# ALiBi attention: queries and keys of a group of heads from one product, their high and low rows put in place by small DMAs and a GpSimd copy

## The chip, the cores and the metric

One Trainium2 chip, of which the kernel uses one core. The metric is the time of one execution of the whole program in microseconds (us): the median of three runs. Before the change they are 1925.3, 1927.13 and 1927.97 us, so the median is 1927.13 us.

## The reference, cut to what matters

The program computes two pre-norm layers on 4 sequences of 512 tokens with 256 channels: latent attention and a mixture of 64 experts, then ALiBi attention and a capacity-limited mixture of 8 experts. The change lies in the ALiBi attention of the second layer, which has 16 heads of 16 channels:

```
qkv = x @ W_qkv                                   # x: 4 x 512 x 256
q, k, v = (to_heads(t) for t in split(qkv, 3))    # 16 heads of 16 channels
attn = q @ k.T / sqrt(16) + alibi_bias + causal_mask
y = softmax(attn) @ v
out = y (heads joined) @ W_o
```

Here `alibi_bias` is a slope per head times the distance between the two tokens. The result is added to x; a normalisation and the router of the next mixture follow, token by token.

## The kernel before, in words

`two_layers` runs four stages one after another, each with its own instruction streams for SP, GpSimd (POOL), TensorE (PE), ScalarE (ACT) and VectorE (DVE): `latent`, `experts`, `attend_and_route` (lines 1379 to 2026, the ALiBi attention, with the router woven in) and `capacity_experts`. Every engine works its stream in the order in which it is written, and engines meet only in semaphores. No planner orders anything here: the order is written out by hand.

**Groups, units, steps.** `attend_and_route` works in 16 groups (4 sequences of 4 groups), one group being 4 heads of one sequence. A group has 16 units: 4 query tiles of 128 tokens (taken in the order 3, 0, 2, 1) by 4 heads; tile q needs (q + 1) x 128 keys under the causal mask. A step is two units, so a group has 8 steps, called 0 to 7 below (`at` in the code). For each unit PE makes the scores into one of four PSUM banks, DVE adds the bias and takes the maximum (L1842), ACT takes the exponential (L1737), PE transposes the probabilities by blocks of 128 x 128 (L1580) into one of two PSUM banks, DVE (even units, L1850) or ACT (odd units, L1743) copies them back, and PE multiplies them with the values (`mixes`, L1597). PE makes the scores of four units at once (`scores`, L1569), always four units ahead: the scores of the first units of group G + 1 are issued in step 6 of group G. In step 2 the finished sums of the group before go through ACT (`copy_mixes`, L1749), are turned back by PE (`turn_back`, L1606) into PSUM bank 7 (`ps_qk`) and are divided by DVE (`norms`, L1858 and L1860).

**Queries and keys.** fp32 operands are split into a high part (rounded to the type that the fast product takes) and a low part (the rest). Four heads lie in four slots of 32 partitions; a head has 16 channels. For each group PE makes two products of 256 x 128 by 256 x 512 into bank 7 (`product`, L1545; each stands in the trace as four instructions): the queries in step 3 and the keys in step 4 of the group before. The weights `w_qk` hold every head twice, so rows 0 to 15 and rows 16 to 31 of a slot are the same. From the query product ACT makes `q_hi` (L1723) and DVE `q_lo` (L1822); from the key product ACT makes `k_masked` (L1729: the rounded keys in rows 16 to 31, zero in rows 0 to 15) and DVE `k_split` (L1828: high keys in rows 0 to 15, low keys in rows 16 to 31). So one product over 32 rows gives q_hi k_hi + q_hi k_lo and one over 16 rows q_lo k_hi. `keys_of` waits until `q_lo` has been made, since both products use bank 7.

**Side work.** From group 4 on, the sequence just finished is taken through the rest in the same steps (`side`): for sequence b in groups 4b + 4 to 4b + 6, called here the first, second and third side group, PE turns the outputs (L1616), multiplies with W_o (L1628), DVE adds (L1869), takes the statistics and normalises (L1874 to L1886, with a root on ACT, L1763), PE turns again (L1638), makes the router's logits (L1649) and counts the tokens of every expert (L1657, L1659), and DVE numbers the slots (L1966). All of this passes through bank 7 too. Groups 0 to 3, 7, 11 and 15 have no side work of this kind and are called plain. Then POOL sends the rows to DRAM by 8 indirect DMAs (`send_rows`, L1504). Sequence 3 is finished behind the last group.

**SP** loads the router's weights and the first expert's (L1477 to L1479) at the start of the stage and then stores x of each sequence (L1483).

Of the kernel before, what the change touches and what calls it, by code (L numbers as in the profile page):

```python
# [859 lines left out]
def experts(nc, x, ident, eps, psum, banks, comb_dram, xT1, v_all, w_out1, w_qk, lo_rows, ins):  # L860
# [5 lines left out]
    with ExitStack() as ctx:  # L866
# [64 lines left out]
        with nc.Block() as block:  # L931
            @block.sync
            def _(sp):
# [22 lines left out]
                sp.dma_start(w_qk[:, :, :, :, :], ins["w_qk"].rearrange("g a (c p) m -> p g a c m", p=P)).then_inc(out_loaded, 16)  # L956
# [422 lines left out]
def attend_and_route(nc, x, ident, eps, banks, xT, v_all, w_qk, lo_rows, w_out, weights, dispatched, out, ins):  # L1379
# [5 lines left out]
    with ExitStack() as ctx:  # L1385
# [9 lines left out]
        q_hi, q_lo = sb("q_hi", [P, 2, S], F32R), sb("q_lo", [P, 2, S], F32R)  # L1395
        k_masked, k_split = sb("k_masked", [P, S], F32R), sb("k_split", [P, 2, S], F32R)
# [31 lines left out]
        q_made, k_made, q_hi_out, k_masked_out = sem("q_made"), sem("k_made"), sem("q_hi_out"), sem("k_masked_out")  # L1428
        q_out, k_out = sem("q_out"), sem("k_out")
# [40 lines left out]

        def pair_tokens(b, h):
            return slice((b * QT + 2 * h) * P, (b * QT + 2 * h + 2) * P)

        with nc.Block() as block:
            @block.sync
            def _(sp):
# [10 lines left out]
            def _(pool):  # L1487
                def stage_values(G):
                    b, g = divmod(G, NG)
                    if G >= NG:  # L1490
# [3 lines left out]
                                     .rearrange("p q (j d) -> p q j d", j=HG)).then_inc(v_staged, 1)  # L1494

# [19 lines left out]
                pool.memset(v_now[:, :, :, :, :], 1.0).then_inc(padded, 1)  # L1515
                pool.wait_ge(padded, 1)
                for G in range(NG):
                    stage_values(G)
                pool.memset(ones[:, :], 1.0).then_inc(made, 1)
                pool.iota(expert_int[:, :], pattern=[[1, E1]], base=0, channel_multiplier=0).then_inc(made, 1)  # L1520
                pool.iota(token_int[:, :], pattern=[[P, NT]], base=0, channel_multiplier=1).then_inc(made, 1)
# [6 lines left out]
                for n, (w, hi, lo) in enumerate(weights):  # L1528
                    pool.wait_ge(first_hi, 2 * n + 2)
                    pool.tensor_tensor(lo[:, :, :], w[:, :, :], hi[:, :, :].bitcast(F32), ALU.subtract)  # L1530
                for G in range(NG, GROUPS):
                    stage_values(G)
                    if G in (NG + 6, 2 * NG + 6):
                        send_rows((G - 10) // NG)
                send_rows(2)
                send_rows(3)
                pool.wait_ge(sent, 16 * 2 * NT)

            @block.tensor
# [795 lines left out]
```

## Time and profile before

| | |
|---|---|
| runs | 1925.3, 1927.13, 1927.97 us, median 1927.13 |
| the profiled execution | 1929.56 us, its span 1927.8 us |
| mean granted TensorE clock | 0.945 |
| busy share of the span | PE 91%, PEld 75%, DVE 58%, ACT 46%, POOL 38% |
| the ALiBi stage, first product to the last group's `turn_back` | 1273.4 to 1612 us |

The profile is of one execution. PE is TensorE's products, PEld its weight loads. "Idle before" is the time in which an engine did nothing ahead of the instruction, with the instruction that released it behind the arrow. PEclk is the granted clock as a share of the full 2.4 GHz: 1.00 is the upper level and 0.50 the lower one, 1.2 GHz. A matmul's printed duration holds its way through the array, so the pace of PE is read from the distance between starts. "SPq" is a DMA issued by SP.

### The profile page before, as it was taken

The page shows a single profiled execution, that of the slowest core. Times are in us where ns is not written, and L with a number is a line of the kernel's source. Part 1 is how long each engine was busy: PE and PEld are TensorE (multiplying, and loading weights), DVE is VectorE, ACT ScalarE, POOL GpSimd, SP SyncE. Part 2 cuts the span into 40 slices and gives each one's busy share as a digit, 9 for nine tenths or more (in the row PEclk, how much of TensorE's full clock was granted, in tenths as well). Part 3 has the DMA queues.
Part 4 walks back from the last instruction along what each step waited for, and adds up shares of the span by engine and source line. Part 5 has one row for each costly group of instructions (what it writes and reads, how often), then busy time and mean ns, then how long its engine had stood idle before and what let it go on. Part 6 is the DMA issues. An engine that isn't in the chain of part 4 may idle for free. (4 is left out here: it accounts for less than half of the span.)

```text
span 1927.8 us, 31429 instructions
## 1 busy us (share of the span) xinstructions
PE 1755.5 (91%) x11478; PEld 1452.8 (75%) x11478; DVE 1112.3 (58%) x2739; ACT 888.5 (46%) x1868; POOL 734.4 (38%) x612
## 2 busy tenths in 40 slices
PE   6899999999999799999999999868988886699997
PEld 3678788788887688888888888745555554598987
DVE  3776677677777654444444444546766765344453
ACT  3666666666666232223222222227656664122221
POOL 2544544544554434434343444320110102155454
PEclk8899999999999799999999999979979997799999
DMA  6200000000000332222232221110000001334331
GB/s 177 83 1 2 1 1 2 2 1 2 2 2 1 103 99 77 78 80 86 85 85 85 85 85 61 34 44 2 12 12 24 24 12 42 100 102 105 92 101 22
DMA packets 87135, 97.16 MB, mean 50 GB/s; under 512 B 17727, under 2 KB 65216, under 8 KB 86984
## 3 DMA queue, kind: packets, MB, share of 16 engines
q1 hardware_dynamic: 72644, 83.26, 13.7%
q0 software_dynamic: 7296, 8.47, 2.2%
q10 hardware_dynamic: 7044, 3.43, 0.7%
q8 instruction: 93, 1.52, 0.3%
q14 instruction: 58, 0.48, 0.1%
HBM read 78.43 MB, written 17.47 MB: 50 GB/s over the span
## 5 line engine op out<-in xcount | busy, mean ns | idle before, releaser
L318 POOL TENSOR_TENSOR l_probs<-l_probs,l_inverses 128x512 f32<-128x512 f32 x256 | 260.7, 1040 | 294.6 <-DVE l_inverses L793 294.6
L1211 POOL TENSOR_TENSOR e_scaled<-e_gate,e_weight 128x512 f32<-128x512 f32 x132 | 170.7, 1294 | 344.7 <-ACT e_gate L1142 339.8
L1311 DVE TENSOR_TENSOR e_hidden<-psum,e_scaled 128x512 f32<-128x512 f32 x132 | 91.3, 691 | 317.9 <-POOL e_scaled L1211 317.7
L1142 ACT ACTIVATE e_gate<-psum 128x512 f32<-128x512 f32 x132 | 78.9, 598 | 401.7 <-PE psum L1023 401.7
L780 DVE TENSOR_REDUCE l_neg_max<-psum 128x2 f32<-128x1024 f32 x128 | 156.5, 1223 | 82.2 <-PE psum L478 81.7
L639 ACT ACTIVATE l_probs<-psum,l_neg_max 128x512 f32<-128x512 f32 x256 | 175.1, 698 | 1.4 <-DVE l_neg_max L780 1.3
L648 ACT CAST l_probsT_hi<-psum 128x512 fp32r<-128x512 f32 x256 | 139.4, 596 | 74.8 <-PE psum L486 74.6
L786 DVE TENSOR_TENSOR l_probsT_lo<-psum,l_probsT_hi 128x512 fp32r<-128x512 f32 x256 | 163.7, 675 | 11.5 <-ACT l_probsT_hi L648 11.3
L1023 PE MATMUL psum<-e_xT_hi,e_w_hi 128*128 128x512 f32 x528 | 166.6, 397 | 1.9 <-DVE e_hidden L1311 1.9
L1023 PE MATMUL psum<-e_xT_lo,e_w_hi 128*128 128x512 f32 x528 | 167.4, 398 | 0.0
L1023 PE MATMUL psum<-e_xT_hi,e_w_lo 128*128 128x512 f32 x528 | 165.8, 395 | 0.0
L1038 PE MATMUL psum<-e_w_hi,e_hidden_hi 128*128 128x256 f32 x528 | 153.0, 290 | 7.6 <-DVE e_hidden_lo L1315 7.6
L486 PE MATMUL psum<-ident,l_probs 128*128 128x128 f32 x1024 | 142.0, 280 | 12.7 <-POOL l_probs L318 12.4
L486 PEld LDWEIGHTS psum<-ident,l_probs 128*128 128x128 f32 x1024 | 122.7, 145 | 38.3 <-POOL l_probs L318 22.4
L1038 PE MATMUL psum<-e_w_hi,e_hidden_lo 128*128 128x256 f32 x528 | 150.0, 284 | 0.0
L1038 PE MATMUL psum<-e_w_lo,e_hidden_hi 128*128 128x256 f32 x528 | 149.8, 284 | 0.0
L500 PE MATMUL psum<-l_probsT_hi,l_c_parts 128*128 128x256 f32 x512 | 146.2, 306 | 0.2 <-DVE l_UT L804 0.2
L1737 ACT ACTIVATE a_probs<-a_probs,a_neg_max 128x512 f32<-128x512 f32 (+3 forms) x256 | 129.6, 555 | 26.5 <-DVE a_neg_max L1842 26.3
L1580 PE MATMUL psum<-ident,a_probs 128*128 128x128 f32 x640 | 109.7, 300 | 34.3 <-DVE a_probsT L1850 20.4
L1580 PEld LDWEIGHTS psum<-ident,a_probs 128*128 128x128 f32 x640 | 80.6, 153 | 72.5 <-ACT a_probs L1737 38.7
L1842 DVE CUSTOM_DVE_ANT_0 a_probs<-psum,a_biases 128x512 f32<-128x512 f32 (+3 forms) x256 | 115.8, 486 | 21.7 <-issue 17.5
L1315 DVE TENSOR_TENSOR e_hidden_lo<-e_hidden,e_hidden_hi 128x512 fp32r<-128x512 f32 x132 | 120.9, 916 | 0.1
(289 smaller groups left out, 4224.7 us busy)
## 6 DMA issues: line engine op xcount, KB each, us to landing
e_weight<-comb_dram SPq DMA_DIRECT2D x264, 128.0 KB, 2.9
w<-in_w SPq DMA_DIRECT2D x16, 1024.0 KB, 5.9
e_w_raw<-in_w_gu SPq DMA_DIRECT2D x33, 256.0 KB, 3.3
dispatched_dram<-l_UT SPq DMA_DIRECT2D x8, 650.0 KB, 6.4
rows<-dispatched_dram SPq DMA_DIRECT2D x8, 650.0 KB, 8.6
e_w_raw<-in_w_d SPq DMA_DIRECT2D x33, 128.0 KB, 3.4
x<-in_hidden SPq DMA_DIRECT2D x4, 512.0 KB, 4.9
l_w_o<-in_w_o ACTq DMA_DIRECT2D x1, 2048.0 KB, 14.1
```

Source lines behind the costliest of these rows:

```text
L318: pool.tensor_tensor(probs[:, q, :], probs[:, q, :], inverses[:, k % 4, i:i + 1].to_broadcast([P, S]), ALU.mult).then_inc(scaled, 1)
L486: m = pe.transpose(ps_t[i][:, c * P:(c + 1) * P], probs[:, 2 * (k % 2) + i, c * P:(c + 1) * P], ident[:, :])
L500: m = pe.matmul(to, c_parts[:, par, c, :], probsT_hi[:, i, c, :], start=(c == 0), stop=(c == QT - 1))
L639: m = act.activation(probs[:, q, :], ps_s[q], ACT.Exp, bias=neg_max[:, k % 4, i:i + 1], accum_out=sums[:, k % 4, i:i + 1])
L648: act.copy(probsT_hi[:, k % 2, :, i * P:(i + 1) * P], ps_t[i].rearrange("p (k n) -> p k n", k=QT)).then_inc(hi_done, 1)
L780: dve.tensor_reduce(neg_max[:, k % 4, :], two, AX.X, ALU.max, negate=True).then_inc(maxed, 1)
L786: dve.tensor_tensor(probsT_lo[:, k % 2, :, at], ps_t[i].rearrange("p (k n) -> p k n", k=QT), probsT_hi[:, k % 2, :, at].bitcast(F32), ALU. ...
L1023: m = pe.matmul(to, w[:, g % 2, p, at:at + P], xs[:, c, tokens(b)], start=(w is w_hi and xs is xT_hi and c == 0), stop=(w is w_lo and c == ...
L1038: m = pe.matmul(ps_o[b % 2][:, q * D:(q + 1) * D], hs[:, n % 4, q * P:(q + 1) * P], w[:, g % 2, p, GU:GU + D], start=(p == 0 and q % 2 == ...
L1211: pool.tensor_tensor(scaled[:, u, :], gate[:, u, :], weight[:, n % 4, :], ALU.mult).then_inc(scaled_done, 1)
L1580: m = pe.transpose(ps_t[n % 2][:, j * P:(j + 1) * P], probs[:, n % RING1, j * P:(j + 1) * P], ident[:, :])
L1737: act.activation(at, at, ACT.Exp, bias=neg_max[:, i:i + 1], scale=-1.0).then_inc(exped, 1)
```

## The change

The weights `w_qk` now hold, for each group and slot, the 16 query columns and then the 16 key columns of a head, so one product gives queries in rows 0 to 15 and keys in rows 16 to 31 (`queries_keys`, in step 0 of the group before instead of steps 3 and 4). ACT makes `high` from it with a scale per row (1/4 for queries, 1 for keys) and DVE makes `low`, also in step 0. POOL copies all of `low` to `keys_both` (`copy_low`). SP then copies the high keys of each slot to rows 0 to 15 of `keys_both` (4 DMAs of 16 rows of 2 KB), waits for them, and copies the high queries of each slot over the high keys in `high` (4 more). The scores of the group wait for these last four. `turn_back` waits for `low`, and the side work is moved to other steps: earlier by two or three, as bank 7 is free in steps 4 to 7. SP's stores and POOL's staging, sending and splitting are put in order with the new work.

```
     qkv = a["L1_attn_W_qkv"]
-    qk = qkv[:, 0:2 * D].reshape(D, 2, NG, HG, HD1).transpose(2, 1, 0, 3, 4)
-    out["w_qk"] = np.concatenate([qk, qk], -1).reshape(NG, 2, D, P)
+    out["w_qk"] = qkv[:, 0:2 * D].reshape(D, 2, NG, HG, HD1).transpose(2, 0, 3, 1, 4).reshape(NG, D, P)
...
+        def half_slot(t, G, j, h):
+            at = j * SLOT + h * HD1
+            return t[at:at + HD1, G % 2, :].bitcast(F32)
...   SP
-                for b in range(B):
-                    sp.wait_ge(x_added, 2 * b + 2)
-                    sp.dma_start(outv[:, token_tiles(b), :], x[:, token_tiles(b), :]).then_inc(x_stored, 16)
+                for G in range(GROUPS):
+                    sp.wait_ge(high_out, G + 1)
+                    sp.wait_ge(low_copied, G + 1)
+                    for j in range(HG):
+                        sp.dma_start(half_slot(keys_both, G, j, 0), half_slot(high, G, j, 1)).then_inc(keys_moved, 16)
+                    sp.wait_ge(keys_moved, 16 * HG * (G + 1))
+                    for j in range(HG):
+                        sp.dma_start(half_slot(high, G, j, 1), half_slot(high, G, j, 0)).then_inc(queries_moved, 16)
+                    if G % NG == 2 and G > NG:
+                        b = G // NG - 1
+                        sp.wait_ge(x_added, 2 * b + 2)
+                        sp.dma_start(outv[:, token_tiles(b), :], x[:, token_tiles(b), :]).then_inc(x_stored, 16)
...   GpSimd
+                def copy_low(G):
+                    pool.wait_ge(low_out, G + 1)
+                    if G >= 2:
+                        pool.wait_ge(scored, (G - 1) * GU)
+                    pool.tensor_copy(keys_both[:, G % 2, :], low[:, G % 2, :].bitcast(F32)).then_inc(low_copied, 1)
...
+                for G in range(GROUPS):
+                    if G + 1 < GROUPS:
+                        copy_low(G + 1)
+                    if G >= 1 and G + NG - 1 < GROUPS:
+                        stage_values(G + NG - 1)
+                    if G in (1, 3):
+                        w, hi, lo = weights[G // 2]
+                        pool.wait_ge(first_hi, G + 1)
+                        pool.tensor_tensor(lo[:, :, :], w[:, :, :], hi[:, :, :].bitcast(F32), ALU.subtract)
+                    if G >= NG and G % NG == 2:
+                        send_rows(G // NG - 1)
+                send_rows(B - 1)
...   TensorE
                     G = k // GU
                     if k % GU == 0:
-                        pe.wait_ge(k_out, G + 1)
+                        pe.wait_ge(queries_moved, 16 * HG * (G + 1))
...
-                    if at == 2 and G > 0:
+                    if at == 0 and G + 1 < GROUPS:
                         b = G // NG - 1
+                        if G >= 2:
+                            pe.wait_ge(normed, G - 1)
                         if b >= 0 and G % NG == 1:
                             pe.wait_ge(x_added, 2 * b + 2)
...
+                        queries_keys(G + 1)
+                    if at == 2 and G > 0:
+                        pe.wait_ge(low_out, min(G + 2, GROUPS))
                         turn_back(G - 1)
-                    if at == 3 and G + 1 < GROUPS:
-                        queries(G + 1)
-                    if at == 4 and G + 1 < GROUPS:
-                        keys_of(G + 1)
-                    if at == 6 and G >= NG and G + 1 < GROUPS:
-                        pe.wait_ge(k_out, G + 2)
+                    if at == 4 and G >= NG:
+                        pe.wait_ge(normed, G)
...   ScalarE, in step 0
+                def highs(G):
+                    act.wait_ge(qk_made, G + 1)
+                    act.mul(high[:, G % 2, :], ps_qk, row_scale[:, 0:1]).then_inc(high_out, 1)
...   VectorE, in step 0
+                def lows(G):
+                    dve.wait_ge(high_out, G + 1)
+                    dve.scalar_tensor_tensor(low[:, G % 2, :], ps_qk, row_scale[:, 0:1], high[:, G % 2, :].bitcast(F32),
+                                             ALU.mult, ALU.subtract).then_inc(low_out, 1)
...   VectorE, at the start
                 for h in range(H1):
+                    if h == HG:
+                        lows(0)
                     dve.tensor_scalar(biases[:, h, :], distance[:, :], float(slopes[h]), None, ALU.mult).then_inc(biased, 1)
```

Of the side work, as (side group, step) counted from 0: PE turns the outputs in (0, 4) and (0, 5) instead of (0, 6) and (0, 7), multiplies with W_o in (0, 6) and (0, 7) instead of (1, 0) and (1, 1), turns the rows in (1, 4) and (1, 5) instead of (1, 6) and (1, 7), makes the logits in (1, 6) instead of (2, 0) and counts in (2, 4) instead of (2, 7). DVE takes the statistics in (1, 1), normalises in (1, 3), numbers in (2, 1) and fills the rest of the routing into (2, 2) to (2, 5), before in (2, 3) to (3, 0); the root on ACT moves from (1, 4) to (1, 2).

## Rows read from the trace of the kernel before

**Rows 1.** Page, part 1: busy us (share of the span) and instructions of each engine.

```profile
PE 1755.5 (91%) x11478; PEld 1452.8 (75%) x11478; DVE 1112.3 (58%) x2739; ACT 888.5 (46%) x1868; POOL 734.4 (38%) x612
```

**Rows 2.** Stretch: length; busy of PE, PEld, DVE, ACT, POOL (instructions); clock; DMA share; GB/s.

```profile
1332.00:1352.00 20.00, 17.93 (x200) 11.29 (x199) 14.11 (x70) 15.45 (x36) 1.51 (x1) 1.00 0.01 2
```

**Rows 3.** Timeline of PE in one plain group: start, us, what, idle before.

```profile
1336.16 1.98 PE L1545 MATMUL psum<-xT,w_qk 128*128 128x512 f32 x4
1337.99 0.82 PE L1580 MATMUL psum<-ident,a_probs 128*128 128x128 f32 x6
...
1339.56 1.98 PE L1545 MATMUL psum<-xT,w_qk 128*128 128x512 f32 x4 [0.32 <-DVE a_q_lo L1822]
...
1343.60 0.63 PE L1580 MATMUL psum<-ident,a_probs 128*128 128x128 f32 x4 [1.05 <-DVE a_probsT L1850]
1344.31 0.51 PE L1569 MATMUL psum<-a_k_split,a_q_hi 32*128 32x512 f32 x4
...
1348.70 1.25 PE L1580 MATMUL psum<-ident,a_probs 128*128 128x128 f32 x8
...
1353.34 1.98 PE L1545 MATMUL psum<-xT,w_qk 128*128 128x512 f32 x4
```

**Rows 4.** Timeline of ACT and DVE in and behind the same group.

```profile
1341.58 0.69 ACT L1729 ACTIVATE a_k_masked<-psum,lo_rows 128x512 fp32r<-128x512 f32 x1 [1.43 <-PE psum L1545]
...
1342.91 0.55 DVE L1850 COPY a_probsT<-psum 128x384 f32<-128x384 f32 x1
...
1348.62 0.57 ACT L1743 COPY a_probsT<-psum 128x512 f32<-128x512 f32 x1
...
1349.37 0.69 DVE L1850 COPY a_probsT<-psum 128x512 f32<-128x512 f32 x1 [0.22 <-PE psum L1580]
...
1356.00 0.69 DVE L1822 SCALAR_TENSOR_TENSOR a_q_lo<-psum,a_q_hi 128x512 fp32r<-128x512 f32 x1 [1.54 <-ACT a_q_hi L1723]
```

**Rows 5.** Timeline of PE: the first and the last of the 15 query products in step 3.

```profile
1301.30 2.52 PE L1545 MATMUL psum<-xT,w_qk 128*128 128x512 f32 x4
...
1583.70 1.98 PE L1545 MATMUL psum<-xT,w_qk 128*128 128x512 f32 x4
```

**Rows 6.** Line L296, ns min/median/max, on POOL; timeline of POOL, one send of eight.

```profile
L296 POOL CAST l_cq_ones<-l_cq x4: 602/604/607, 27.3 to 408.4; 64x512 fp32r<-64x512 f32 x4
...
1602.47 0.98 POOL L1504 DMA_INDIRECT dispatched_dram<-a_rows,a_send  x1 [0.30 <-issue]
```

**Rows 7.** Timeline of SP: two copies inside the core's memory, a store.

```profile
324.88 0.50 SPq L238 DMA_DIRECT2D l_q_low<-l_kb_hi  x1
325.42 0.59 SPq L238 DMA_DIRECT2D l_q_low<-l_kb_lo  x1
...
1619.22 0.37 SPq L1483 DMA_DIRECT2D out<-x  x1
```

**Rows 8.** DMA issues by line: count, KB each, median us from issue to landing.

```profile
l_q_low<-l_kb_lo SPq DMA_DIRECT2D x64, 2.0 KB, 1.7
...
e_w_raw<-in_w_d SPq DMA_DIRECT2D x33, 128.0 KB, 3.4
```

**Rows 9.** Timeline of the start of the stage.

```profile
1275.39 8.00 DVE L2007 TENSOR_SCALAR a_biases<-a_distance 128x512 f32<-128x512 f32 x16 [3.07 <-POOL a_distance L1512]
...
1284.04 3.78 PE L1545 MATMUL psum<-xT,w_qk 128*128 128x512 f32 x4 [8.71 <-DVE a_q_lo L1822]
...
1289.33 0.80 PE L1569 MATMUL psum<-a_k_split,a_q_hi 32*128 32x512 f32 x4 [1.50 <-DVE a_k_split L1828]
```

**Rows 10.** PE by stretch of 1 us: us, busy (instructions), granted clock, DMA share, GB/s.

```profile
1281.00:1282.00 1.00, 0.00 (x0) 0.50 0.45 151
...
1427.00:1428.00 1.00, 0.24 (x7) 1.00 0.00 0
...
1429.00:1430.00 1.00, 1.00 (x21) 0.50 0.00 0
...
1435.00:1436.00 1.00, 1.00 (x17) 0.73 0.06 16
```

More of the change, by code:

```diff
@@ L1394, in attend_and_route @@
         biases = sb("biases", [P, H1, S])
-        q_hi, q_lo = sb("q_hi", [P, 2, S], F32R), sb("q_lo", [P, 2, S], F32R)
-        k_masked, k_split = sb("k_masked", [P, S], F32R), sb("k_split", [P, 2, S], F32R)
+        high, low, keys_both = (sb(n, [P, 2, S], F32R) for n in ("high", "low", "keys_both"))
+        row_scale = sb("row_scale", [P, 1])
         v_now = sb("v_now", [P, NG, QT, HG, SLOT])
@@ L1515, in _ @@
                 pool.memset(v_now[:, :, :, :, :], 1.0).then_inc(padded, 1)
+                pool.memset(ones[:, :], 1.0).then_inc(made, 1)
+                pool.iota(expert_int[:, :], pattern=[[1, E1]], base=0, channel_multiplier=0).then_inc(made, 1)
+                pool.iota(token_int[:, :], pattern=[[P, NT]], base=0, channel_multiplier=1).then_inc(made, 1)
+                copy_low(0)
                 pool.wait_ge(padded, 1)
@@ L1527, in _ @@
                 pool.wait_ge(made, 6)
[L1528 to L1536, printed above, removed]
+                for G in range(GROUPS):
[10 more added lines that the diff above has]
+                send_rows(B - 1)
                 pool.wait_ge(sent, 16 * 2 * NT)
@@ L1565, in scores @@
                     q = tile(k) * P
-                    for qs, r0 in ((q_hi, SLOT), (q_lo, HD1)):
+                    for qs, r0 in ((high, SLOT), (low, HD1)):
                         for n in range(k, k + HG):
@@ L1569, in scores @@
                             m = pe.matmul(ps_s[n % 4][:, 0:keys(n)], qs[r:r + r0, G % 2, q:q + P],
-                                          k_split[r:r + r0, G % 2, 0:keys(n)],
+                                          keys_both[r:r + r0, G % 2, 0:keys(n)],
                                           start=(r0 == SLOT), stop=(r0 == HD1))
@@ L1781, in step @@
                     copy(n + 1)
-                    if at == 3 and G + 1 < GROUPS:
-                        queries_high(G + 1)
-                    if at == 4 and G + 1 < GROUPS:
-                        keys_masked(G + 1)
+                    if at == 0 and G + 1 < GROUPS:
+                        highs(G + 1)
                     if G < NG and at == 6:
@@ L1789, in side @@
                 def side(b, at):
-                    if at == (0, 6):
+                    if at == (0, 4):
                         copy_y(b, 0, ps_qk)
-                    if at == (0, 7):
+                    if at == (0, 5):
                         copy_y(b, 1, ps_qk)
+                    if at == (1, 2):
+                        root(b)
                     if at == (1, 4):
-                        root(b)
-                    if at == (1, 6):
                         copy_x(b, 0, ps_qk)
-                    if at == (1, 7):
+                    if at == (1, 5):
                         copy_x(b, 1, ps_qk)
-                    if at == (2, 2):
+                    if at == (2, 0):
                         exps_of_gates(b)
-                queries_high(0)
-                keys_masked(0)
+                act.wait_ge(row_scaled, 1)
+                highs(0)
                 exps(0)
```

101 lines of the change are left out of this document (37 added, 64 removed).

## The prediction

> **What bounds the kernel now.** The page comes first: PE is busy 91% of the span, no other engine over 58% [rows 1], so PE's time is what a change must free. Then the stage: in a plain stretch of 20 us PE is busy 17.93 us, ACT 15.45 and DVE 14.11, at the upper clock [rows 2]. PE leads, but ACT follows closely: a shorter PE soon waits for ACT and DVE. Third, PE's timeline over one plain group, from the query product at 1336.16 to the next at 1353.34, 17.18 us [rows 3]. What follows a product starts 1.83 us after it (1337.99 less 1336.16). Three waits are to be seen: 0.32 us before the key product, for `q_lo`; 1.05 us at 1343.60; and some 0.4 us before step 0, which stays. The 1.05 us come from the key product itself: ACT idles 1.43 us for it before `k_masked` at 1341.58, and DVE copies probabilities at 1342.91 only after `k_split` [rows 4], while PE waits for that copy. The 15 products of step 3 start from 1301.30 to 1583.70 [rows 5], 20.2 us apart on average: groups with side work take some 3 to 10 us more than the plain 17.2.
>
> **The change, part by part, in a plain group.** *Removed from PE.* One product of two, 1.83 us, the wait of 0.32 and the wait of 1.05: 3.20 us [rows 3]. The other product only moves from step 3 to step 0. On ACT and DVE one operation each goes (0.69 us for `k_masked` [rows 4]).
>
> *New waits on PE.* I walk the new group from the end of its product, t = 0. Before, step 0's transposes and scores ended at 1348.70; the product now follows them. ACT has finished its last copy at 1349.19 (1348.62 + 0.57 [rows 4]) and then stands still until the product ends, about 1.5 us, since `highs` is queued ahead of the next exponentials. `high` runs from 0.2 to 0.9 and `low` from 0.9 to 1.6, both 0.69 as their nearest kin [rows 4]. DVE's copy of unit 2, before the change at 1349.37, stands behind `low`: 1.6 to 2.3. PE has by then done step 1 (8 transposes and the products with the values, 1.8 us) and waits some 0.6 us in step 2 for the PSUM bank. Steps 3 to 6 used to hide ACT and DVE under two products. Without these, PE waits about 0.3 us for unit 6's copy, 0.2 for the maxima before the scores of step 4, and 0.5 in all for copies and exponentials in steps 5 and 6: some 1.0 us. New waits: 1.6 us, bounded by 0 (ACT and DVE keep up as they do in steps 1 to 3) and 3.2 (the loop is ACT's, nothing gained). I take 1.6, by the walk. Net gain: 3.20 - 1.6 = 1.6 us, so a plain group takes 15.6 us.
>
> *The chain to the scores.* The scores of the next group in step 6 must wait for all eight DMAs. PE without waits takes 4.64 us for steps 1 to 3 (1348.70 to 1353.34) and 3.14 for steps 4 to 6 (1336.16 to 1344.31, 8.15 us, less two products and the two waits) [rows 3], so the cover is 7.8 us plus 1.6 of new waits, 9.4 us. The chain: `low` ends at 1.6; POOL's copy, not in the trace at this size, takes 0.6 like its casts of 64x512 [rows 6], with 0.1 to wake: 2.3. SP issues four copies; two copies in succession start 0.54 us apart, a store occupies the queue 0.37 us [rows 7]. A copy of 2 KB lands 1.7 us after issue [rows 8]. The new ones have 32 KB in 16 rows, so at the low end a hop is 3 x 0.37 + 1.7 = 2.8 us, at the high end each lands like the loads of 128 KB, 3 x 0.59 + 3.4 = 5.2. I take 3 x 0.54 + 1.7 = 3.3, as rows of 2 KB on the same path are nearest. Two hops and 0.2 us to wake SP twice and PE: 2.3 + 6.6 + 0.2 = 9.1 us (8.1 to 12.9). It fits under 9.4, with 0.3 us to spare: hidden, but barely; whatever exceeds 9.4 is waited for in each plain group, and the transposes, `mixes` and side work of steps 6 and 7 are queued behind. On the page "DMA: Bandwidth & Descriptors" of the Trainium skill, section "Anatomy of one DMA", the fixed cost of a DMA is about 2.0 us. The landing of 1.7 us [rows 8] is a little below it; with 2.0 the two hops would be 0.6 us longer, 0.3 over the cover, and the sum below would lose some 2 us.
>
> *The other waits.* `turn_back` waits for `low`, ready at 1.6, and is reached after 3: nothing. The wait for `normed` in step 4 is for a DVE operation of step 2: nothing. POOL also sends rows: 8 sends at 1.28 us (0.98 + 0.30 [rows 6]) are 10.2 us, started near step 5 of the third side group. They reach some 3.4 us past the next product's end, so that `copy_low` of groups 7 and 11 starts at 3.4 instead of 1.7: their chain ends at 10.8, 1.4 late, and 0.2 us of their gain is left. SP's store of 512 KB is queued behind the eight copies of its group and costs SP 0.37 us: nothing. The staging of values on POOL is three groups ahead: nothing.
>
> *Side groups.* PE's side work is unchanged and only sits elsewhere. In the first (outputs turned, W_o) and the second (root, router) I take the same 1.6 us: there the new waits are partly filled with side work, and the chain has 1 us and more extra cover. In the third, DVE's routing (some 5.5 us) is squeezed into five steps that also hold the maxima; I take 0.8 us (-1 to 1.6).
>
> *The start.* Now the scores of group 0 begin at 1289.33, after 16 biases (8.0 us from 1275.39), `q_lo` and a key product that takes 3.78 us at the lower clock [rows 9]. After the change `low` stands behind four biases (1275.39 + 2.0 + 0.7 = 1278.1), POOL's copy ends near 1279, but the first DMAs lie behind the two weight loads, which keep the DMA engines at 0.45 even in 1281 to 1282 [rows 10]. They land near 1282.5, the second hop at 1285.8: scores 3.4 us earlier. As PE is at the lower clock there, the moved product costs 2 us more in group 0, and its removed one was at the upper; I take 2.5 us (0 to 4).
>
> **Sum.** Groups 0 to 3: 4 x 1.6 = 6.4. Groups 7 and 11: 2 x 0.2 = 0.4. Three first and three second side groups: 6 x 1.6 = 9.6. Three third ones: 2.4. Start: 2.5. Group 15 makes no product. Total 21.3 us. The profiled execution of 1929.56 us (span 1927.8, 1.8 us around it) would take 1908.3; it is 2.4 us over the median of the runs, 1927.13, so the median becomes 1905.8 us.
>
> **The rivals.** *PE gains in full* (0.08). The 1.6 us of new waits don't come: 14 groups gain 3.2 us, with the start 47 us, 1880. For it: PE is the busiest engine [rows 2]. Against: ACT must stand still for the product in its queue, as it does now [rows 4].
>
> *ACT and DVE take it all* (0.13). The new waits are 3.2 us; only the start is left: 1925. For it: ACT is at 15.45 of 20 us [rows 2], and of 17.2 us busy some 13.3 a group. Against: it loses one operation.
>
> *The DMA chain sets the pace* (0.11), the rival on the slow side. At the high end, 12.9 us, the scores come 3.5 us late in the six plain groups, 2.5 in three first side groups (two turnings of 0.5 us as extra cover) and 2 in three third ones: 34.5 us less the 20 that the rest gains, so 13 us slower, 1940. It decides from a chain of about 11.2 us, a hop of 4.3: then 1.8 us in 12 groups eat the gain. For it: two hops in series for each group, in a queue with others. Against: 64 copies on the same path with a median of 1.7 us [rows 8].
>
> *The clock falls* (0.11). In the third side group a stretch in which PE was busy 0.24 of 1 us was followed by the lower level, 1.2 GHz, from 1429 to within 1435 to 1436 [rows 10], about 7 us, which at half pace costs at most 3.5 us. Plain groups stay at the upper level although they wait 1.05 us once [rows 2, 3]; after the change the waits are more but shorter (0.6 at most). One fall in each of 11 groups that are plain or first side groups or nearly so would cost 38 us: 17 us slower, 1944. The page "TensorE: Matmul & The Clock Gate" of the Trainium skill, in "A second HAM failure mode", tells of just such frequent small idles between groups of matmuls that make the clock swing; in the plain groups here the trace shows none so far, and by that rule the 1944 would be the forecast.
>
> **How the numbers follow.** The forecast has 0.57: 1905.8 us, by itself 1894 to 1916 (waits of 0.9 to 2.3 us a group, chain up to 10 us). Faster or slower by 0.2%, 3.9 us, is what can be told from no change: faster is below 1923.3, slower above 1931.0. Faster: the forecast, the full gain, half of "ACT takes it all" (0.06) and the short end of the chain rival (0.02): 0.73. Same: the rest of these two, 0.09. Slower: most of the chain and the clock, 0.18. The range from 1888 to 1933 leaves out the full gain and the long ends of the slow rivals, 0.2.
>
> **What would show it.** Right: L1545 with half its instructions; a plain group of 15 to 16 us; waits of PE after L1580 spread over steps 2 to 6; the DMA landing at 1.7 to 2 us; no wait of L1569 for a DMA, or a few tenths. Wrong: PE waiting at L1569 for `high` or `keys_both` by more than 1 us (the chain); a granted clock below 1.00 in groups 1 to 3 (the clock); plain groups of 14 us (no new waits) or of 17 (ACT). The start is right if the first scores come near 12.5 us after the first product instead of 16.

## The result and the profile after

The changed kernel takes 1914.47 us (median, 1912.01 to 1919.26), the kernel before 1927.33 beside it: 0.994 of the time, 95% interval 0.9923 to 0.9957, some 13 us faster. The forecast was 1905.8 with a range of 1888 to 1933: the sign is right, two fifths of the forecast gain are missing, and the gain comes from other places than the forecast said.

The page of the changed kernel, part 1, against [rows 1]:

```profile
PE 1736.9 (91%) x11414; PEld 1448.1 (76%) x11414; DVE 1103.0 (58%) x2724; ACT 881.3 (46%) x1852; POOL 744.5 (39%) x628
```

PE has 64 instructions less (the products are halved), yet its share of the span is the same. PE's busy time fell by 18.6 us and the span of this execution by 10.3. The whole ALiBi stage of the changed kernel, from the first product to the last turning back (length; busy of PE, PEld, DVE, ACT, POOL with instructions; clock; DMA share; GB/s):

```profile
1278.70:1599.20 320.50, 265.95 (x2713) 180.10 (x2713) 222.50 (x1116) 207.81 (x446) 55.33 (x72) 0.87 0.13 36
```

The stage took 338.6 us before, at a mean clock of 0.90; now 320.5 at 0.87. It is 18.1 us shorter, although the mean clock is lower in this profile (a second profile, below, has 0.91 at nearly the same length). What TensorE waits for (total us, times, longest):

```profile
PE psum L1590 <- DMA a_high<-a_high: 24.9, 10, 12.4
PE psum L1601 <- DVE a_probsT L1857: 23.5, 33, 1.9
```

The first row is new: it is the wait for the high rows that the forecast had at "none, or a few tenths"; 12.4 us of it lie ahead of the first scores, where TensorE waited before too [rows 9]. Where it comes from, on the timelines of groups 1 and 2 of the changed kernel (start, us, what, idle before):

```profile
1301.61 0.69 ACT L1744 ACTIVATE a_high<-psum,a_row_scale 128x512 fp32r<-128x512 f32 x1 [3.09 <-PE psum L1575]
1302.33 0.75 DVE L1835 SCALAR_TENSOR_TENSOR a_low<-psum,a_row_scale,a_high 128x512 fp32r<-128x512 f32 x1 [3.26 <-ACT a_high L1744]
1303.22 0.61 POOL L1519 CAST a_keys_both<-a_low 128x512 fp32r<-128x512 f32 x1 [14.66 <-DVE a_low L1835]
1303.91 2.40 SPq L1492 DMA_DIRECT2D a_keys_both<-a_high  x4
1307.68 2.40 SPq L1495 DMA_DIRECT2D a_high<-a_high  x4
1311.47 0.50 PE L1590 MATMUL psum<-a_keys_both,a_high 32*128 32x512 f32 x4 [1.33 <-DMA a_high<-a_high]
...
1319.90 2.40 SPq L1492 DMA_DIRECT2D a_keys_both<-a_high  x4
1323.68 2.41 SPq L1495 DMA_DIRECT2D a_high<-a_high  x4
1328.60 0.80 PE L1590 MATMUL psum<-a_keys_both,a_high 32*128 32x512 f32 x4 [1.96 <-DMA a_high<-a_high]
```

Read it as a chain. In group 1 the high rows start at 1301.61, the first hop is issued at 1303.91, the second at 1307.68, and the scores start at 1311.47, 9.86 us after the high rows. Each hop is 3.8 us: four issues of 0.60 and a landing. TensorE had been ready 1.33 us before. In group 2 the second hop takes 4.92 us (1323.68 to 1328.60). What the clock does behind that wait:

```profile
1322.00:1326.00 4.00, 3.63 (x58) 2.35 (x46) 3.84 (x22) 3.45 (x10) 0.00 (x0) 1.00 0.17 37
1326.00:1330.00 4.00, 1.99 (x13) 0.95 (x12) 0.78 (x5) 2.10 (x5) 1.82 (x1) 0.76 0.08 18
1330.00:1334.00 4.00, 4.00 (x36) 3.03 (x35) 3.35 (x13) 2.92 (x5) 2.73 (x1) 0.50 0.01 2
1334.00:1338.00 4.00, 4.00 (x38) 2.55 (x36) 1.04 (x8) 1.74 (x4) 0.00 (x0) 0.89 0.00 0
```

The third number from the end is the granted clock: 1.00, then 0.76, then 0.50, which is 1.2 in place of 2.4 GHz. A PE that is "busy" for 4.00 of 4 us at 0.50 does about half the work: a product stands at 3.78 us at the lower level [rows 9] and at 1.98 at the upper [rows 3].

Where the 18.1 us lie, cut at the start of each group's turning back in step 2 (us, before less after; the forecast's terms beside them):

| stretch | measured | forecast |
|---|---|---|
| first product to step 2 of group 4 (start, plain groups 0 to 3) | 95.3 - 94.7 = 0.6 | 2.5 + 6.4 |
| the three first side groups (from 4, 8, 12) | 4.3 | 4.8 |
| the three second side groups (from 5, 9, 13) | 7.0 + 5.0 + 2.4 = 14.5 | 4.8 |
| the three third side groups (from 6, 10, 14) | 4.5 | 2.4 |
| groups 7 and 11 | -5.8 | 0.4 |

The plain groups, on which the forecast spent most of its words, gained next to nothing. The second side groups gained three times their term. Both hold in the second profile too (0.2 us lost up to step 2 of group 4, 13.1 gained in the second side groups); the rows below them do not keep their size there (third side groups 12.0, groups 7 and 11 -9.9). These two findings are what the experiments are for.

### The profile page after: what moved, and what is told of

Same layout as the page of the kernel before. It is cut to its first block and busy times, and to the rows that moved or that the text cites. A ratio compares the mean times of both kernels' runs of the same rounds, so it can differ in the third digit from the quotient of the medians.

```text
span 1917.5 us, 31445 instructions
## 1 busy us (share of the span) xinstructions
PE 1736.9 (91%) x11414; PEld 1448.1 (76%) x11414; DVE 1103.0 (58%) x2724; ACT 881.3 (46%) x1852; POOL 744.5 (39%) x628
## 5 line engine op out<-in xcount | busy, mean ns | idle before, releaser
L486 PE MATMUL psum<-ident,l_probs 128*128 128x128 f32 x1024 | 142.6, 281 | 12.5 <-POOL l_probs L318 12.1
L1601 PE MATMUL psum<-ident,a_probs 128*128 128x128 f32 x640 | 114.9, 312 | 28.5 <-DVE a_probsT L1857 23.5
```

Source lines behind the costliest of these rows:

```text
L486: m = pe.transpose(ps_t[i][:, c * P:(c + 1) * P], probs[:, 2 * (k % 2) + i, c * P:(c + 1) * P], ident[:, :])
L1601: m = pe.transpose(ps_t[n % 2][:, j * P:(j + 1) * P], probs[:, n % RING1, j * P:(j + 1) * P], ident[:, :])
```

## The experiments

Each time is a median with its ratio to the kernel before on the same chip and the 95% interval of that ratio. The medians of the kernel before differ by up to 3 us between the chips, so differences of that size between two rows tell nothing.

| kernel | us | ratio to before | ALiBi stage, us |
|---|---|---|---|
| before | 1924 to 1927 | 1 | 338.6 |
| changed | 1914.5 | 0.994 (0.9923 to 0.9957) | 320.5 |
| changed, again | 1914.4 | 0.9939 (0.9915 to 0.9963) | 319.7 |
| no DMA hops | 1885.9 | 0.9802 (0.9784 to 0.982) | 292.0 |
| one DMA a hop | 1884.7 | 0.9788 (0.9768 to 0.9809) | 292.5 |
| late root | 1928.9 | 1.002 (1.0001 to 1.0039) | 341.6 |
| one DMA a hop, late root | 1899.9 | 0.9874 (0.9847 to 0.99) | 308.0 |
| before, early root | 1920.9 | 0.9971 (0.9958 to 0.9984) | 328.1 |
| filled waits | 1909.1 | 0.9918 (0.9899 to 0.9937) | 312.2 |
| four DMAs, alternating rows | 1901.8 | 0.9874 (0.9859 to 0.989) | 309.7 |
| 32 rows in the low product | 1908.8 | 0.991 (0.9881 to 0.9938) | 312.8 |
| one DMA a hop, other queue order | 1883.8 | 0.9785 (0.977 to 0.9799) | 288.7 |

**The changed kernel again.**

> The changed kernel as it is, profiled once more. It tells how much of a difference between two profiles is drift. Theory 1 (the chain of the two DMA hops paces the plain groups, and the clock falls where TensorE waits for it): the same groups wait and the same stretches lose clock, the ALiBi stage is 320 us within 3, and the time 1914.5 within 0.2%. Theory 2 (ScalarE's and VectorE's own loop paces the plain groups): the same stage length, but the waits for the DMAs move from group to group. In both, the 5.3 us by which the stages ahead of ALiBi ended later in the first profile of the changed kernel do not come back in full if they are drift.

The time and the stage came out as expected; the stretches that lose clock did not all come back, as group 6 below shows. The stages ahead drift: the first product of ALiBi starts anywhere from 1271 to 1279 us in the profiles of all these kernels, which share those stages. So the stage's own length, not the span, is compared between profiles. The same groups wait: 1.3, 2.2, 2.0, 0.8 and 0.8 us in groups 1 to 5, then 4.8 in group 8 and 4.5 in group 12 (2.3 and 2.9 in the first profile). The clock behaves otherwise. Group 6 in the first profile and in the second (TensorE's longest wait on the timeline, then the whole group as a stretch):

```profile
1415.70 0.84 PE L1601 MATMUL psum<-ident,a_probs 128*128 128x128 f32 x6 [1.90 <-DVE a_probsT L1857]
1411.75:1432.53 20.78, 18.03 (x169) 12.21 (x165) 15.19 (x84) 11.92 (x27) 8.70 (x11) 0.75 0.19 59
...
1415.84 0.85 PE L1601 MATMUL psum<-ident,a_probs 128*128 128x128 f32 x6 [1.90 <-DVE a_probsT L1857]
1411.88:1429.96 18.08, 13.94 (x168) 9.21 (x165) 14.95 (x84) 11.65 (x27) 6.65 (x8) 1.00 0.18 54
```

The same kernel has the same wait of 1.90 us in the same place; in one profile the clock falls to 0.50 right behind it (a mean of 0.75 in the group, 2.7 us more), in the other it stays at 1.00.

**Without the hops.** SP's eight DMAs a group go, and TensorE waits for GpSimd's copy instead. This kernel leaves out the placing of the high rows, so its scores are not those of the reference:

```
-  for j in range(HG): sp.dma_start(half_slot(keys_both, G, j, 0), half_slot(high, G, j, 1))...
-  sp.wait_ge(keys_moved, 16 * HG * (G + 1))
-  for j in range(HG): sp.dma_start(half_slot(high, G, j, 1), half_slot(high, G, j, 0))...
-  pe.wait_ge(queries_moved, 16 * HG * (G + 1))
+  pe.wait_ge(low_copied, G + 1)
```

> Both DMA hops are left out: the scores read whatever stands in the other rows of the high keys and queries, and wait only for GpSimd's copy of the low ones. So what is left out is the placing of the high rows, and the time is that of the rest. Theory 1: the waits of TensorE for the high rows (24.9 us on the matmul side, 12.4 of it before the first scores) go, the start shrinks by 3 to 7 us, the plain groups by 1 to 1.5 us each, and the falls of the clock in groups 1, 7 and 11 go too: 20 to 25 us less than the changed kernel, about 1890 to 1895 us. Theory 2: only the start and a little more, 3 to 5 us less, about 1910 us.

28.6 us less, more than theory 1 said and far from theory 2. Of the waits at the scores only one is left, at the start:

```profile
PE psum L1585 <- POOL a_keys_both L1514: 4.7, 1, 4.7
```

A plain group (step 2 of group 1 to step 2 of group 2 and on) takes 15.11, 15.12 and 15.17 us, where the changed kernel has 19.16, 17.52 and 15.95 and the kernel before 17.18. The second of the three, from one turning back to the next without the hops:

```profile
1322.98 0.66 PE L1622 MATMUL psum<-ident,a_yT 128*128 128x128 f32 x4
...
1338.10 0.66 PE L1622 MATMUL psum<-ident,a_yT 128*128 128x128 f32 x4
```

So ScalarE and VectorE do not hold a plain group at 17. Their claim is 1.1 us: the net gain of a clean plain group is 17.18 - 15.1 = 2.1 us of the 3.20 that went. The changed kernel shows the same two short waits as this one, 0.81 in step 2 and 0.24 in step 4:

```profile
1319.89 0.42 PE L1601 MATMUL psum<-ident,a_probs 128*128 128x128 f32 x2 [0.81 <-DVE a_probsT L1857]
...
1322.93 0.30 PE L1601 MATMUL psum<-ident,a_probs 128*128 128x128 f32 x1 [0.24 <-DVE a_probsT L1857]
```

**One DMA a hop.** If high and low channels stand in alternate rows, one DMA with a step of two rows moves all four heads:

```
-  for j in range(HG):
-      sp.dma_start(half_slot(keys_both, G, j, 0), half_slot(high, G, j, 1)).then_inc(keys_moved, 16)
+  sp.dma_start(every_second(keys_both, G, 0), every_second(high, G, 1)).then_inc(keys_moved, 16)
   # every_second(t, G, h): t[h:P:2, G % 2, :]; the second hop likewise
-  for qs, r0 in ((high, SLOT), (low, HD1)):     # the low product reads 16 rows
+  for qs in (high, low):                        # both read the slot's 32 rows
-  .transpose(2, 0, 3, 1, 4)                     # order of w_qk's columns
+  .transpose(2, 0, 3, 4, 1)
```

> Rows of high and low channels stand alternately, so that each hop is one DMA of 64 rows in place of four; the scores, the low copy and the rest are as in the changed kernel. Theory 1: a hop falls from 3.8 us to 2.1 to 2.5 (one issue of 0.6 and the landing), the chain from product to scores from 10 or 11 us to about 7, below the 8.7 to 9.2 us that TensorE has other work; the waits for the high rows go in the plain groups: 15 to 20 us less than the changed kernel, about 1895 to 1900 us. Theory 2: 2 to 4 us less, from the start alone, about 1911 us. If one DMA of four times the rows takes as long as four, about 1914.

29.8 us less, and this kernel computes everything: it beats both kernels. The hops on SP's timeline of group 2:

```profile
1314.64 0.47 SPq L1490 DMA_DIRECT2D a_keys_both<-a_high  x1
1316.57 0.47 SPq L1492 DMA_DIRECT2D a_high<-a_high  x1
```

A hop is 1.93 us in place of 3.78, although it moves the same bytes, and the second is issued 4.15 us after the high rows start, in place of 6.01. TensorE's waits for it are 10.8 us in 3 (9.0 at the start); plain groups take 15.09, 15.09 and 15.15. With the hops at half their length the kernel is where it is with no hops at all. The expected gain was too small by 10 us. The waits for the high rows fell by 14.1 us, from 24.9; the rest goes with the clock and, as the control below shows, in part with the new order of the rows.

**The waits filled.** Two products that nobody reads are put ahead of the wait in three groups:

```
   if k % GU == 0:
+      if G in (2, 8, 12):
+          pe.wait_ge(low_out, G + 1)
+          for c in range(DC): pe.matmul(ps_qk, w_qk[:, 0, c, :], xT[:, c, 0:S], start=True, stop=True)
       pe.wait_ge(queries_moved, 16 * HG * (G + 1))
```

> The changed kernel with two products of queries and keys more, whose results nobody reads, put into TensorE's wait for the high rows ahead of the first scores of groups 2, 8 and 12: 2 us of work each at the full clock, in waits of 2.0 to 2.2, 2.3 to 4.8 and 2.9 to 4.5 us. The chain of the DMAs is as long as before. Theory 1 (half of what such a wait costs is the clock that falls behind it): no fall of the granted clock behind the wait of group 2, less of one behind the others; the interval from group 1 to group 2 falls from 19.2 us to 17.1 to 17.5, and 4 to 9 us go in all, about 1906 to 1910 us. Rival (the lower clock is hidden, the waits alone cost): the same time within 1 us, or up to 1.5 us more.

5 us less by the medians; the intervals overlap, so the total is weak evidence. The trace is not. The interval from group 1 to group 2 fell from 19.16 and 19.31 us to 16.87, a little below the band expected, the one from group 11 to 12 from 21.84 and 20.50 to 18.20, and the one from group 7 to 8 is 18.14 where the two profiles had 18.28 and 23.72. PE by stretch in the filled kernel, where the fall was:

```profile
1324.00:1328.00 4.00, 3.49 (x45) 2.10 (x44) 2.81 (x14) 2.25 (x5) 3.74 (x1) 1.00 0.01 2
1328.00:1332.00 4.00, 4.00 (x39) 2.35 (x37) 1.86 (x10) 2.69 (x7) 0.82 (x1) 1.00 0.00 0
```

The chain is nearly as long as before (the scores start 10.7 us after the high rows, where the two profiles had 10.9 and 11.1), more work was added, and yet the group is 2.3 us shorter (19.16 less 16.87), with the clock at 1.00 throughout. Of the 4.1 us by which this group was longer than with short hops, some 2.0 thus went with the fall of the clock, 0.3 are the shorter chain, and the other 1.8 are the rest of the wait.

**The root put back.** In the changed kernel the statistics, the root and the normalising return to their old places, later in the second side group (slot 1). The turnings of the rows return with them, and the logits, which need them, go one step later. In outline, as (slot, step):

```
   # ScalarE, VectorE and TensorE, places in slot 1:
-  statistics (1, 1), root (1, 2), normalise (1, 3), turn_x (1, 4) and (1, 5), route (1, 6)
+  statistics (1, 3), root (1, 4), normalise (1, 5), turn_x (1, 6) and (1, 7), route (1, 7)
```

> The changed kernel with the statistics, the root and what follows from them put back to the places in the order that they had before: statistics at part 3 of slot 1, root at part 4, normalising at part 5, turns at parts 6 and 7. Only the side groups are touched. Theory 1 (the gain of 5 to 7 us in groups 5 and 9 is the early root, which spares a stall of TensorE and the fall of the clock behind it): 10 to 14 us more than the changed kernel, about 1926 us, with the granted clock below 1.00 again behind the root. Rival (the gain there is the key product that went): at most 3 us more, about 1916 us.

14.4 us more: theory 1, just above its range. The second side groups take 25.91, 25.79 and 25.80 us; before they took 25.63, 25.47 and 22.92, with early root 18.59, 20.48 and 20.48. **Without the move of the root and what follows it the change gains nothing**: 1.002 of the time before, interval 1.0001 to 1.0039.

**The same with one DMA a hop**, so that hardly any wait for the high rows is mixed in:

> The kernel with one DMA a hop, with the statistics, the root and what follows from them at the places of the kernel before. Theory 1 (the root between two tables' loads stalls TensorE late in the slot and the clock falls behind it, whatever the chain of DMAs does): the three second side groups take 23 to 26 us in place of 18.6, 13 to 20 us more than with one DMA alone, 1898 to 1905 us. Rival (the long groups of the late root need the waits for the high rows as well): at most 4 us more, 1884 to 1889 us.

15.2 us more than with one DMA and the early root, second side groups of 25.90, 25.64 and 22.21 us. The two effects add: the place of the root and what follows it is worth 14.4 us with four DMAs a hop and 15.2 with one, the hops 29.8 with the early root and 29.0 with the late one. This kernel behind step 2 of group 5, ScalarE and PE on the timeline:

```profile
1378.57 1.28 ACT L1774 ACT_TABLE_LOAD   x1
1379.86 0.30 ACT L1774 ACTIVATE a_std<-a_meanvar,eps 128x4 f32<-128x4 f32 x1
1380.18 1.28 ACT L1748 ACT_TABLE_LOAD   x1
...
1379.70 0.85 PE L1598 MATMUL psum<-ident,a_probs 128*128 128x128 f32 x6 [1.62 <-DVE a_probsT L1853]
1382.03 0.69 PE L1598 MATMUL psum<-ident,a_probs 128*128 128x128 f32 x2 [1.00 <-ACT a_probs L1748]
```

The same group by stretch:

```profile
1376.00:1380.00 4.00, 2.11 (x37) 1.46 (x26) 4.00 (x22) 3.44 (x7) 0.00 (x0) 1.00 0.49 164
1380.00:1384.00 4.00, 2.83 (x21) 1.55 (x23) 3.32 (x15) 3.89 (x8) 0.00 (x0) 0.58 0.00 0
1384.00:1388.00 4.00, 4.00 (x42) 2.78 (x35) 2.98 (x13) 2.08 (x4) 0.00 (x0) 0.57 0.02 4
1388.00:1392.00 4.00, 3.23 (x25) 3.02 (x24) 0.72 (x6) 1.81 (x3) 0.00 (x0) 0.86 0.00 0
1392.00:1396.00 4.00, 4.00 (x16) 2.26 (x15) 1.24 (x8) 0.58 (x1) 0.00 (x0) 0.50 0.00 0
```

And with the early root (one DMA a hop) by stretch:

```profile
1380.00:1384.00 4.00, 2.27 (x40) 1.64 (x40) 3.93 (x24) 3.96 (x7) 0.40 (x1) 1.00 0.50 165
1384.00:1388.00 4.00, 3.88 (x45) 2.73 (x43) 3.69 (x18) 3.51 (x9) 0.00 (x0) 1.00 0.00 0
1388.00:1392.00 4.00, 4.00 (x57) 3.36 (x50) 2.97 (x13) 3.03 (x7) 0.00 (x0) 1.00 0.01 4
1392.00:1396.00 4.00, 4.00 (x41) 2.59 (x39) 2.14 (x15) 2.57 (x7) 0.00 (x0) 1.00 0.00 0
```

Both have the two table loads of 1.28 us. TensorE's waits in the group differ by 1.8 us only (4.3 against 2.5), the group by 7.3. The rest goes with the clock: late, the loads' stall is followed by 16 us at a mean of 0.50 to 0.86 in each stretch, in which the side work's products run as well (the fall comes ahead of them, at 1380 us, where the first of them starts at 1384.63); early, the clock never leaves 1.00 in this group (in the third second side group of the same kernel its mean is 0.83). Why the early stall (PE busy 2.27 of 4 us) leaves the clock alone and the late one (2.11, then 2.83) does not, these runs do not tell.

**The early root alone, in the kernel before.**

```
-  statistics (1, 3), root (1, 4), normalise (1, 5)
+  statistics (1, 1), root (1, 2), normalise (1, 3)
```

> The kernel before, with one thing of the change alone: the statistics, the root and the normalising at parts 1, 2 and 3 of slot 1. The queries and keys are still two products. Theory 1 (the second side groups gained 7 us each from the root's place alone, by a stall of TensorE and the lower clock behind it that go): the three second side groups fall from 25.5 us to 19 to 21, so 14 to 20 us less than before, about 1907 to 1913 us, nearly the whole gain of the change. Rival (the gain there needs the second product to go as well): at most 4 us less, about 1921 to 1927 us.

4.6 us less, just past the rival's bound and far from theory 1: the second side groups take 21.99, 23.57 and 23.57 us where they took 25.63, 25.47 and 22.92. In the first of them the kernel before waits long behind the loads, and the clock falls there (PE's wait on the timeline, then below the stretch behind it):

```profile
1400.73 0.44 PE L1580 MATMUL psum<-ident,a_probs 128*128 128x128 f32 x2 [2.87 <-ACT a_probs L1737]
```

```profile
1401.00:1404.00 3.00, 2.58 (x15) 1.47 (x14) 0.99 (x3) 1.61 (x5) 0.00 (x0) 0.57 0.02 5
1404.00:1407.00 3.00, 3.00 (x33) 2.22 (x32) 2.41 (x12) 2.08 (x4) 0.00 (x0) 0.50 0.00 0
```

With the root early that wait is gone, but the clock falls all the same, later in the group:

```profile
1403.00:1406.00 3.00, 2.99 (x31) 2.66 (x30) 1.37 (x9) 2.77 (x6) 0.00 (x0) 1.00 0.00 0
1406.00:1409.00 3.00, 3.00 (x27) 2.10 (x25) 1.80 (x13) 0.89 (x2) 0.00 (x0) 0.52 0.01 3
1409.00:1412.00 3.00, 3.00 (x49) 2.18 (x48) 2.27 (x12) 2.43 (x8) 0.41 (x1) 0.91 0.02 5
```

So the gain in these groups needs both the move and the second product's going: 14.5 us in the three together with both, 4.9 with the root's move alone, -3.5 with one product and the late root. One thing is mixed in: here only the statistics, the root and the normalising move, while in the changed kernel the turnings and the logits move as well. What these two are worth by themselves was not tested. What brings this fall about, with no stall just ahead of it, stays open.

**A control for the number of DMAs.** Alternating rows as in the kernel with one DMA a hop, but four DMAs of 16 rows again:

```
+  for j in range(HG): sp.dma_start(every_second(keys_both, G, j, 0), every_second(high, G, j, 1))...
```

> A control for the kernel with one DMA a hop: rows of high and low channels stand alternately as there, and the scores read 32 rows in both products as there, but each hop is four DMAs of 16 rows again. Theory 1 (the number of DMAs in a chain, by their issue one after the other, makes the difference): the hop is 3.8 us again, the chain 10 to 11 us, TensorE waits 24 to 30 us in all for the high rows, and the time is 1912 to 1918 us. Rival (the new order of the rows or the 32 rows of the low product do it): 1884 to 1890 us.

1901.8: neither. Against one DMA a hop the number of DMAs is worth 17 us; 12.7 of the 29.8 us came with the order of the rows and what hangs on it. By itself the order need not be worth anything: the kernel without hops has the old order and is as fast as one DMA a hop with the new. The wait rows hardly tell the two apart:

```profile
PE psum L1589 <- DMA a_high<-a_high: 25.4, 9, 12.1
```

Hops are 3.66 us instead of 3.78, TensorE's waits in groups 1 to 5 are 1.1, 1.8, 1.3, 0.6 and 0.8, a little shorter than the changed kernel's, and several groups with no such wait are 1 to 2 us shorter. Two causes were left: the low product of 32 rows, or the shorter hop.

**32 rows in the low product**, the rows as in the changed kernel:

```
-  for qs, r0 in ((high, SLOT), (low, HD1)):     # qs[r:r + r0, ...], keys_both[r:r + r0, ...]
+  for qs in (high, low):                        # qs[r:r + SLOT, ...], keys_both[r:r + SLOT, ...]
```

> The changed kernel, where only the low product of the scores reads 32 rows of each slot in place of 16 (the rows more hold the products of low queries' and low keys' channels, a term too small to see). The kernel with four DMAs a hop and alternating rows came out at 1901.8 us where 1912 to 1918 was expected; two things set it apart from the changed kernel, this one and the order of the rows, by which its hops are 0.1 us shorter. Theory A (the 32 rows of the low product make the difference, by the matmuls or by the granted clock): 1900 to 1906 us. Theory B (the shorter hops do, made larger by the clock that falls less often behind the waits): 1912 to 1917 us, with hops of 3.8 us and the same falls of the clock.

1908.8, between the two theories again, and its interval (0.9881 to 0.9938) overlaps that of the changed kernel (0.9915 to 0.9963). How the 12.7 us split between the 32 rows and the 0.1 us of the hop is open.

**The queues in another order.** One DMA a hop; the first expert's loads go behind group 0's copies on SP, and GpSimd's sending one group later:

```
   sp: [group 0's two hops], then dma_start(w1), dma_start(w2)
   pool: copy_low(G + 1); send_rows(...) at G % NG == 3 instead of 2
```

> One DMA a hop, and two things more in the order of the queues: the loads of the first expert's weights go on SP's queue behind the copies of group 0 instead of ahead of them, and GpSimd sends the rows of a batch one group later, behind the low copy. Theory 1: the 9.0 us that TensorE still waits at the start and the 1.8 us in two later waits for the high rows shrink to about 6 and 0: 3 to 6 us less than with one DMA alone, 1879 to 1882 us. Rival (other work, the four biases on VectorE above all, ends last at the start, and the later waits are covered): within 1.5 us of 1884.7. If the later sending delays the experts' rows, slower than that.

1883.8 against 1884.7: the rival's side, no gain that can be told (the ALiBi stage is 3.8 us shorter in the one profile of each, so a small gain is not excluded). The scores do start earlier, 10.7 us after the first product in place of 11.0, and the waits in groups 8 and 12 are gone. At the start VectorE is busy with the biases until 1284.25, after the scores have started at 1283.80, and then waits 0.90 us for the scores; so still earlier scores could save no more than that 0.9 us:

```profile
1278.85 5.40 DVE L2013 TENSOR_SCALAR a_biases<-a_distance 128x512 f32<-128x512 f32 x12
1285.15 0.06 DVE L1845 MEMSET a_carrier<- 1x1 f32 x1 [0.90 <-PE psum L1588]
```

## Why the prediction was right in sign and short in size

- **"Removed from PE", 3.20 us a plain group: right.** The products are halved, and a plain group without the hops falls by 2.1 us, which is 3.20 less the two waits of 0.81 and 0.24.
- **"New waits on PE", 1.6 us: too high by 0.5.** The walk found the wait in step 2 (0.6 forecast, 0.81 measured); the waits of steps 5 and 6 (0.5) did not come. Clean groups are 15.1 us, not 15.6.
- **"The chain to the scores", 9.1 us under a cover of 9.4: the term that failed.** From the product's end the chain is 2.4 to 2.5 to the issue (2.3 forecast), and two hops of 3.8 (3.3 forecast, in a band of 2.8 to 5.2): 10.0 us in groups 1 and 4, and 11.1 in group 2, where the second hop took 4.9. The issues are 0.60 apart, not 0.54 [rows 7], and the landing is 1.9 us, not the 1.7 of the copies of 2 KB [rows 8]:

```profile
a_keys_both<-a_high SPq DMA_DIRECT2D x64, 32.0 KB, 1.9
```

  The cover is 8.7 to 9.3 us, since the waits of steps 5 and 6 that were counted in it did not come. So 0.3 us to spare became 0.7 to 2 us late. A sum that ends "hidden, but barely" had no right to cost it at nothing. By the 2.0 us of "Anatomy of one DMA" on the page "DMA: Bandwidth & Descriptors" of the Trainium skill, a figure fitted there to DMAs that GpSimd issues, the chain would have been 0.3 over its cover; the 1.9 us measured here, for copies that SP issues, are nearer to that than to the row used.
- **"The clock falls", a rival at 0.11 and priced at one fall in each of 11 groups: it came in part, through the chain.** It was kept apart from the rival of the chain, but the wait and the fall come together: in group 2 they cost some 2 us each. Of the 28.5 us by which the ALiBi stage without hops is shorter, 5.4 lie ahead of step 2 of group 1. Of the other 23.1 us the waits for the high rows are 11.2; the remaining 12 go with the clock, as far as the traces tell. In the second profile of the changed kernel the same sum has 16.6 us of waits and 6 of the rest, so the split is rough. The page "TensorE: Matmul & The Clock Gate" of the Trainium skill, in "A second HAM failure mode", tells of a clock that swings by small idles between groups of matmuls. This trace agrees in that the fall went when the idle of group 2 was filled with work; but the clean groups with their waits of 0.81 and 0.24 us stay at 1.00, so 1944 us did not come.
- **"The other waits", groups 7 and 11, 0.2 us of gain each: too high.** GpSimd's sending made the low copy late as forecast (forecast 1.7 us; measured 1.6 and 1.2 in one profile, 3.9 and 3.5 in the other: the cast starts 3.1 and 2.7, or 5.5 and 5.1, after the high rows in place of 1.5), but on top of a chain that was already late, with the fall of the clock behind it: 5.8 us lost, 9.9 in the second profile.
- **"Side groups", 1.6 us for the second ones: mis-sized by a factor of three, to the other side.** The forecast had PE's side work "only sits elsewhere" and priced the move at nothing. With one product the place of the root and what follows it is worth 14 to 15 us; alone in the kernel before, the root's is worth 4.6. The trace of before held the sign: a wait of 2.87 us behind the table loads and a clock of 0.57 and 0.50 behind it (shown above), which the forecast did not price.
- **"The start", 2.5 us: measured 1.7.** The first scores came 14.3 us after the first product, not 12.5, because four biases took 3.15 us in place of 2.0 and the hops 7.6 in place of 6.8. Shorter hops bring more: with one DMA a hop the scores start 11.0 us after the first product and step 2 of group 1 comes 4.8 us sooner than in the changed kernel. Beyond that there is little: with no hops the scores start at 6.7, yet step 2 comes only 0.6 us sooner again, as the maxima wait for the biases.

Two errors of opposite sign, the chain and the clock against the root, left a total inside the range. That is luck; the sum itself was not right.

## What to carry to other kernels

Cost a chain of small DMAs by issues times their pitch plus a landing for each hop, and when it fits under its cover by less than its own uncertainty, shorten it: one DMA over rows with a step took half the time of four with the same bytes. Price a new wait of TensorE by the wait and by the clock behind it, looked up in the stretches behind waits of like length in the trace, and as a range, since the same wait of 1.90 us had a fall behind it in one profile and none in the other. When a change also moves work from one place to another, try each without the other: here the change without the move gained nothing and the root's move without the change 4.6 us, where both together gained 13.

## What the runs showed of the hardware

- A copy inside the core's memory of 64 rows and 128 KB landed as fast as one of 16 rows and 32 KB: a hop of 1.93 us in all, where the small one takes 1.9 to land behind four issues of 0.60.
- Some hops take 4.3 to 5.1 us instead of 3.8; the second ones of groups 2 and 5 and the first of group 3 do so in both profiles of the changed kernel, the first ones of groups 7, 10 and 12 only in one. In the second hop of group 2 and in the first hop of group 3 the instruction queue q8 moved a packet beside the copies; in four hops of usual length (both of group 1, the first of group 2, the second of group 3) it moved none. Its rows in the second hop of group 2 (DMA queues of the changed kernel: packets, MB, share of 16 engines):

```profile
q1 hardware_dynamic: 128, 0.13, 10.9%
q8 instruction: 1, 0.02, 1.6%
q14 instruction: 1, 0.01, 0.6%
```

  That fetching instructions lengthens the hop is argued from this, not shown.
- TensorE's clock fell to 1.2 GHz for stretches also where no long wait stood just ahead (the kernel before with the early root, 1406 us: the last wait there is 0.78 us, 7 us ahead), and did not always fall behind the same wait (1.90 us in group 6 of the changed kernel). Two kernels whose hops differ by 0.1 us, with 32 rows in both low products, are 7.0 us apart (1901.8 and 1908.8, their intervals just overlapping). As the traces read, small shifts of the waits can change where the clock falls, and so the time, by more than their own length; that is argued, not shown.
